# Second layer norm's statistics: row sums and squared differences on ScalarE in place of bn_stats on VectorE

## What was changed

The copy of the projection becomes two activations, one per tile, each with an accumulator output that gives the row sums. A small activation scales the sums to minus the mean, and two more square x minus the mean and accumulate the squares. VectorE's bn_stats and the seven small operations go; GpSimd gets one operation more per group, that scales the squares and adds the epsilon. The squares themselves are written over a part of the rows that the normalization fills later.

```diff
             def layer_norm_2(g):
                 gt = tiles_of(g)
-                pool.wait_ge(stats2_done, g + 1)
-                nc.gpsimd.tensor_tensor(rstd[:, 1, gt], lnt[:, 4, gt], neghalf[:, gt], ALU.pow).then_inc(rstd2_done, 1)
+                pool.wait_ge(squares_done, G_LAST[g] + 1)
+                nc.gpsimd.tensor_scalar(var[:, gt], squares[:, gt], 1.0 / (D * X_SCALE ** 2), LN_EPS / X_SCALE ** 2, ALU.mult,
+                                        ALU.add).then_inc(var_done, 1)
+                pool.wait_ge(var_done, g + 1)
+                nc.gpsimd.tensor_tensor(rstd[:, 1, gt], var[:, gt], neghalf[:, gt], ALU.pow).then_inc(rstd2_done, 1)
                 pool.wait_ge(rstd2_done, g + 1)
-                nc.gpsimd.tensor_tensor(shift[:, 1, gt], lnt[:, 3, gt], rstd[:, 1, gt], ALU.mult).then_inc(shift2_done, 1)
+                nc.gpsimd.tensor_tensor(shift[:, 1, gt], mean[:, gt], rstd[:, 1, gt], ALU.mult).then_inc(shift2_done, 1)
...
             def copy_x2(u):
                 act.wait_ge(proj_done, u + 1)
-                nc.scalar.activation(tiles(x, u), ps[:, 7, 0:T].rearrange("p (a d) -> p a d", a=TPU), ACT.Copy).then_inc(x2_done, 1)
+                for a in range(TPU):
+                    t = u * TPU + a
+                    ins = nc.scalar.activation(x[:, t], ps[:, 7, a * P:(a + 1) * P], ACT.Copy, accum_out=sums[:, t:t + 1])
+                ins.then_inc(x2_done, 1)
+
+            def statistics(u):
+
+                act.wait_ge(x2_done, u + 1)
+                nc.scalar.activation(tiles(mean, u), tiles(sums, u), ACT.Copy, scale=-1.0 / D).then_inc(mean_done, 1)
+                act.wait_ge(mean_done, u + 1)
+                for a in range(TPU):
+                    t = u * TPU + a
+                    ins = nc.scalar.activation(rows[:, t, 0:D], x[:, t], ACT.Square, bias=mean[:, t:t + 1],
+                                               accum_out=squares[:, t:t + 1])
+                ins.then_inc(squares_done, 1)
...
                 copy_yT(s)
                 copy_x2(s)
+                statistics(s)
...
-            def statistics(u):
-                dve.wait_ge(x2_done, u + 1)
-                for a in range(TPU):
-                    t = u * TPU + a
-                    nc.vector.bn_stats(st[:, t, :], x[:, t, :]).then_inc(bn2_done, 1)
-
-            def moments_2(g):
-                gt = tiles_of(g)
-                dve.wait_ge(bn2_done, gt.stop)
-                moments(gt.start, gt.stop, -1.0)
-                variance(gt.start, gt.stop, 1.0 / X_SCALE ** 2).then_inc(stats2_done, 1)
...
                 reduce(s, 0)
                 reduce(s, 1)
-                if s >= 1:
-                    statistics(s - 1)
                 quotient(s)
...
-                if s - 1 in ended_by:
-                    moments_2(ended_by[s - 1])
...
-            statistics(U - 1)
-            moments_2(NG - 1)
             choose(FIRST)
```

More of the change, by code:

```diff
@@ L141, in block_kernel @@
         lnt = sb("lnt", [P, 7, NT])
+        sums = sb("sums", [P, NT])
+        mean = sb("mean", [P, NT])
+        squares = sb("squares", [P, NT])
+        var = sb("var", [P, NT])
         rstd = sb("rstd", [P, 2, NT])
@@ L254, in block_kernel @@
         x2_done = sem("x2_done")
-        bn2_done = sem("bn2_done")
-        stats2_done = sem("stats2_done")
+        mean_done = sem("mean_done")
+        squares_done = sem("squares_done")
+        var_done = sem("var_done")
         rstd2_done = sem("rstd2_done")
```

## The program it belongs to

```
x = x + attn(layernorm(x))        # x: 16 sequences x 256 tokens x 128, f32; linear attention,
                                  # 16 heads of 8, running sums of k v^T and k over the sequence
x = x + ffn(layernorm(x))         # 8 experts, hidden 512, the 2 best of 8 by router logits

def _layernorm(x, axis=-1, eps=1e-05):
    m = jnp.mean(x, axis=axis, keepdims=True)
    v = jnp.var(x, axis=axis, keepdims=True)
    return (x - m) / jnp.sqrt(v + eps)
```

## The kernel as it stood

| | |
|---|---|
| median of 3 runs | 406.9 us (406.3 to 408.99) |
| profiled execution | 406.99 us, span 405.2 us |
| busy: TensorE / VectorE / ScalarE / GpSimd | 308.9 / 295.7 / 193.0 / 279.6 us |
| granted TensorE clock, mean | 0.897 |
| attention steps, about 50 to 214 us | the stretch that the diff touches |

### One profiled run, no edit

One profiled execution on the slowest core, in us unless ns is written; L12 is line 12 of the kernel. 1 busy time (PEld: TensorE's weight loads), 2 busy tenths in 40 slices (PEclk: granted clock), 3 DMA queues, 4 the chain that ended last, 5 costly groups with the idle time before them and its releaser, 6 DMA issues.

```text
span 405.2 us, 8336 instructions
## 1 busy us (share of the span) xinstructions
PE 308.9 (76%) x2455; PEld 239.0 (59%) x2455; DVE 295.7 (73%) x707; ACT 193.0 (48%) x479; POOL 279.6 (69%) x249
## 2 busy tenths in 40 slices
PE   0799696987899887898941479998999999993000
PEld 0578464664576654675631358887888888882000
DVE  4988958769699899698983667777577666773067
ACT  2598406465511510513141336776677777772073
POOL 3479535999747887887766554788778878887500
PEclk9999999998999998998965559999999999998555
DMA  7980000000000110000111042322433223111198
GB/s 215 334 242 2 1 2 1 1 2 0 0 2 0 35 35 13 33 21 27 44 44 46 26 124 69 96 61 58 127 90 89 81 81 88 53 41 53 45 373 249
DMA packets 24064, 29.41 MB, mean 73 GB/s; under 512 B 3819, under 2 KB 18675, under 8 KB 24022
## 3 DMA queue, kind: packets, MB, share of 16 engines
q1 hardware_dynamic: 18582, 18.99, 15.9%
q0 software_dynamic: 4544, 9.38, 7.2%
q10 hardware_dynamic: 896, 0.50, 0.5%
HBM read 16.19 MB, written 12.67 MB: 71 GB/s over the span
## 4 chain that ended last, share of the span: by engine, by line
PE 27%; DVE 25%; issue 20%; POOL 14%; ACT 8%; DMA 4%; SPq 0%; POOLq 0%; DVEq 0%; ACTq 0%
POOL y_rows L504 12%; PE ps L1175 6%; DVE work L839 5%; DVE nd L845 4%; PE ps L1174 2%; DVE y_s L856 2%; PE ps L1148 2%; DVE wm L747 2%; ACT xs L603 2%; POOL x_rows L468 2%; PE ps L1342 2%; PE ps L1343 2%; PE ps L1344 2%; PE ps L1372 2%; DVE x L1110 1%
## 5 line engine op out<-in xcount | busy, mean ns | idle before, releaser
L504 POOL DMA_INDIRECT y_rows<-kvt,yid x78 | 95.3, 1222 | 30.4 <-issue 21.6
L468 POOL DMA_INDIRECT x_rows<-rows,pos_i x64 | 65.9, 1030 | 30.4 <-issue 17.3
L438 POOL TENSOR_TENSOR kvt<-qk,v 128x1024 f32<-128x1024 f32 x32 | 67.5, 2134 | 26.8 <-PE ps L1179 16.0
L1175 PE MATMUL ps<-kvt,tri 128*128 128x384 f32 (+1 forms) x192 | 70.7, 480 | 11.5 <-DVE work L839 11.5
L669 ACT ACTIVATE wraw<-ps,b1s 128x256 f32<-128x256 f32 x156 | 61.1, 474 | 3.2 <-PE ps L1344 2.5
L1175 PEld LDWEIGHTS ps<-kvt,tri 128*128 128x128 f32 x192 | 37.3, 201 | 32.2 <-issue 16.1
L1058 DVE CAST wraw<-wraw 128x1024 f16<-128x1024 f32 x39 | 27.3, 700 | 34.4 <-ACT wraw L669 33.2
L1062 DVE TENSOR_TENSOR wraw<-wraw 128x1024 f16<-128x1024 f32 x39 | 47.8, 1225 | 1.3
L839 DVE TENSOR_TENSOR work<-ps,qk 128x1152 f32<-128x1152 f32 x32 | 42.2, 1350 | 8.1 <-PE ps L1179 7.9
L1342 PE MATMUL ps<-wraw,w1h 128*128 128x256 f16 x156 | 43.7, 280 | 0.3 <-issue 0.3
L1343 PE MATMUL ps<-wraw,w1h 128*128 128x256 f16 x156 | 43.7, 280 | 0.0
(11 more groups left out here) (211 smaller groups left out, 643.0 us busy)
## 6 DMA issues: line engine op xcount, KB each, us to landing
wraw<-x_rows SPq DMA_DIRECT2D x39, 130.0 KB, 2.2
qk<-y_rows SPq DMA_DIRECT2D x8, 512.0 KB, 6.8
wraw<-in_L_ffn_W_dram SPq DMA_DIRECT2D x1, 2048.0 KB, 12.1
out_dram<-x SPq DMA_DIRECT2D x8, 256.0 KB, 4.3
x<-in_L_attn_x_dram SPq DMA_DIRECT2D x3, 512.0 KB, 9.5
y_rows<-kvt,yid POOLq DMA_INDIRECT x78, 2.6
x_rows<-empty SPq DMA_DIRECT2D x9, 130.0 KB, 4.2
x_rows<-rows,pos_i POOLq DMA_INDIRECT x64, 2.3
```

Source lines behind the costliest of these rows:

```text
L438: nc.gpsimd.tensor_tensor(kvt[:, u % RING, a].rearrange("p (j h i) -> p j h i", j=DH, i=DH), k.unsqueeze(1).broadcast_to([P, DH, H, DH]), ...
L468: nc.gpsimd.indirect_dma_start(out=x_rows, out_offset=bass.IndirectOffsetOnAxis(ap=pos_i[:, c, t:t + 1], axis=0), in_=rows[:, t, :], in_of ...
L504: nc.gpsimd.indirect_dma_start(out=y_rows, in_=ysb[:, n % YG, g], in_offset=None, out_offset=bass.IndirectOffsetOnAxis(ap=yid[:, n, g:g + ...
L1175: nc.tensor.matmul(o, tri[:, :], kv[a][:, cols], start=(a == 0), stop=True)
```

## Expected

It took VectorE to be busy most of each attention step, with ScalarE's denominator late in 7 of 16. Terms: +12.6 + 1 + 0.5 - 1 - 4 = +9 us, less 2, about 7 us: 414 us, range 407.5 to 421.

## Measured

New time over old: 1.010, so slower.

With the change the kernel takes 412.34 us (median of 10 runs, 410.94 to 413.05) against 408.55 us before (10 runs, 406.3 to 409.56): 1.0 % slower, ratio 1.010, 95% interval 1.0077 to 1.0124.

The account below looks back on a forecast made before the run.

Parts of the forecast that it names:

- ScalarE is late in seven steps, and the new work goes straight into all of them: In 7 of 16 attention steps VectorE waits for ScalarE's denominator; about 1.8 us of new ScalarE work each, 12.6 us.
- nearly level steps: The other attention steps, where ScalarE's new work fits into idle time, with perhaps 1 us more where nearly level.
- bn_stats lie in the shadow of the denominator: VectorE's statistics, 7.6 us, run while the denominator is being made; little was on the path, 1 us saved.
- The moments are worth 4 us: VectorE's moments, 0.95 us a group, six groups in the loop, 5.7 us; 4 us counted as saved.
- Tail of GpSimd, 0.5 us: GpSimd gets about 0.5 us more on the path in the kernel's tail.
- Less 2 us for slack on TensorE: Taken off the +9 us sum, since some of the added work should meet slack on TensorE.
- The accumulators: Their hand-over on ScalarE, which no row shows, 0 to 0.8 us a step, within the 1.8 us.

## Afterwards

### Why the prediction was right in its direction and range, and wrong in its terms

**The main cause.** ScalarE takes its instructions in order, and the change puts 1.39 us of new work (the split copy 89.50 to 90.16, then mean and squares, until the first cast at 91.17) between the copy of the projection and the next step's denominator. In the steps in which ScalarE also casts the expert weights it has no idle time there, so VectorE gets its denominator later and the step grows. VectorE waits 3.73 us where it waited 1.95 us; 0.47 us of the difference is the place of the bn_stats that are gone. The three steps that end in such a denominator took 28.1 us before and 32.0 us with the change. TensorE's clock does not explain it, as the clock granted in these steps was 1.00 with the change. Most of the cost is the place. With the same mean and squares one step later, behind the denominator, the kernel took 406.2 us against 412.3 us, and with that done for the first four sequences alone 407.5 us; against the runs of the old kernel beside them these are ratios of 0.9967 and 0.9972, where the change has 1.010. The work is not free there either: the kernel with all of it behind the denominator takes 2.0 us more than one that takes no second statistics at all and uses the first layer norm's instead (404.2 us). The cost of the place thus lies mostly in the steps of the casts; in the traces of these two kernels the later steps differ by 1.3 us.

**Direction and size.** Forecast were 414 us, 407.5 to 421, with slower by over 1% at 0.73. Measured were 412.3 us and a ratio of 1.010 (1.0077 to 1.0124), so the time is inside the range, but the change lies right at the border of 1%, not clear of it. Of the forecast 7 us slower, 3.8 us came. That 414 lies so near to 412.3 is in part luck: the base of the forecast was the median of three runs, 406.9 us, and ten runs gave 408.6; and a ScalarE term that was too large met a correction without a source.

**ScalarE is late in seven steps, and the new work goes straight into all of them.** This is the step that failed in its size: 1.8 us a step times seven gave 12.6 us, plus 1 us in nearly level steps. With ScalarE's new work added and VectorE's statistics kept, the kernel took 414.4 us against 408.2: 6.0 us by the ratio (3.4 to 8.7). The work per step was mis-sized: it is 1.39 us, since start to start a copy of 128x128 with its read takes 0.26 us and a square 0.40 us, less than the busy times suggest. The number of steps was too. One of the seven waits before the change is the first step's, 0.46 us, so ScalarE was late by more than that in six. And the delay does not go straight into all of them. In the three steps behind casts the time does grow by about the new work each time, 3.9 us in all. Over the eleven later steps the kernel without any second statistics takes 104.4 us and the change 107.1 us: 2.7 us, where 1.8 us in each of four late steps would be 7.2 us. Some of these steps do grow by the new work (9.0 us become 10.4 us in one). But two others are shorter by 1.9 us together (11.7 and 11.8 us become 11.1 and 10.4), and there the granted clock differs: without second statistics TensorE waited 3.03 us, its next six matmuls took 3.75 us, and the clock granted in the two steps was 0.78 and 0.92. With the change it waited 1.87 us, the six took 1.96 us, and the clock was 1.00 in both. In one step it is the other way round, 0.84 with the change and 1.00 without. So the clock moves the later steps in both directions, and in these two of them it gave back a part of ScalarE's delay; how much of that is in the medians is not shown.

**bn_stats lie in the shadow of the denominator.** Right, and more fully than forecast (1 us was counted): without any second statistics the kernel took 404.2 us, with the bn_stats kept and only the seven small operations left out 404.0 us. The 7.6 us of bn_stats were free; taking them away made 6.5 us of additional waiting.

**The moments are worth 4 us.** Right in size: with the seven small operations alone left out, 408.2 us became 404.0 us by the medians, and 4.9 us (2.5 to 7.4) by the ratio. They lie between the quotient and the next product, where VectorE has nothing to wait for and TensorE waits for it. But the 4 us are not just six times the 0.95 us that they last. Behind the wait that they lengthen, TensorE's clock can fall. In the step that holds the fourth set of casts six matmuls took 3.23 us with the moments and 1.89 us without, the clock granted in the step was 0.81 against 1.00, and the step behind it took 10.2 us against 8.9. Two other steps with moments and no such fall gave 0.9 and 1.0 us. The longest such wait of TensorE in the attention steps was 4.11 us before, and the six matmuls behind it took 3.39 us, where the same six take 1.89 us at a granted clock of 1.00; the trace of before:

```profile
154.75 3.39 PE L1175 MATMUL ps<-kvt,tri 128*128 128x384 f32 x6 [4.11 <-DVE work L839]
```

and of the change, in the same step:

```profile
160.53 1.96 PE L1180 MATMUL ps<-kvt,tri 128*128 128x384 f32 x6 [1.87 <-DVE work L862]
```

This pair is not owed to the moments alone: with only them left out, TensorE still waited 3.03 us there and the six matmuls took 3.75 us.

**Tail of GpSimd, 0.5 us.** The size agrees: the stretch from the last reciprocal to the end went from 197.1 to 197.5 us. No run isolates it, so that GpSimd is the cause is not shown.

**Less 2 us for slack on TensorE.** This was a correction without a row behind it. It pointed the right way, as the terms were too high, but it hid that the sum before it, 9 us, was 5 us too large. The parts measured separately, ScalarE's work alone and VectorE's relief alone, are +6.0 and -4.7 us by the ratios and give +1.3 us (by the medians +6.2 and -4.0, or +2.2 us). The change measured +3.8 us (3.1 to 5.1). The intervals of the parts are wide enough for both. The single traces point to an interaction: over the eleven later steps ScalarE's work added 0.1 us where VectorE's moments were kept (108.35 to 108.46 us) and 2.7 us where all of VectorE's second statistics were gone (104.42 to 107.10). One trace each does not show it, and the cause stays open.

**The accumulators.** Counted as 0 to 0.8 us a step, which held: with the four accumulator outputs left out the kernel took 409.9 us against 412.3 us, and a step of casts had 0.36 us less ahead of its first cast, 0.09 us for each read. In the two steps of casts whose granted clock was 1.00 in both traces the step itself was 0.38 and 0.37 us shorter.

### What to carry to other kernels

Work moved off a busy engine pays only as far as it was on the path there. Here bn_stats in the shadow of a wait paid nothing, and short operations between a result and the next product paid about what they last, or more where TensorE's clock no longer fell. Moved work costs by where it is put, not by the target's idle share: ScalarE was 48% busy, yet its new work sat in the one stretch without idle time. Place added work behind the value that another engine is waiting for, in the engine's own wait; here that order alone turned 1% slower into no slower than before. A wait that grows by about the duration of the instruction that was taken away is not a loss; compare it with a kernel that has neither.

### What the runs showed that was not expected

- The clock that TensorE gets behind the same idle stretch differs between traces, ahead of anything that any of the edits touches. There is one trace for each of eight kernels, and up to the first step they run the same operations. The first reciprocal started at 61.1 to 61.3 us in the three traces in which the matmuls of 50 to 56 us ran at a granted clock of 1.00 (2.4 GHz), between 62.5 and 63.0 us in four where part of them ran at 0.50 (1.2 GHz), and at 64.2 us in the one, of the change, in which all did. This 3 us is nearly as large as the effect (3.8 us), and the old kernel's own runs spread from 405.0 to 411.0 us. A single span cannot carry a 1% difference; pieces of it, cut at the same instruction and with the granted clock beside them, can. The Trainium skill ("TensorE: Matmul & The Clock Gate", Part 1: The HAM clock gate) states that how long matmuls stay at the lower clock is "run-variable" for one and the same kernel. These traces agree for the same stretch of program in different kernels, with 61.1 to 64.2 us; no run here was traced twice.
- The profile's read of an accumulator lasts 0.18 to 0.20 us but delays the next activation by 0.09 us; its busy time is twice what it costs.
